# Sixteen gathers of layer 2 are issued between the two layers of a graph network, and the rows missing from them are filled in from SBUF

**Profile.** How to read it: one execution, slowest core, us unless ns; L and a number is a source line. 1 busy time by engine, 2 the same in 40 slices (tenths; PEclk the granted TensorE clock), 3 DMA queues, 4 the chain that set the end, 5 groups by cost and what they waited for, 6 DMA issues and landing times.

```text
span 2169.0 us, 46027 instructions
## 1 busy us (share of the span) xinstructions
PE 1820.8 (84%) x10541; PEld 1256.1 (58%) x10696; DVE 1438.4 (66%) x5312; ACT 672.2 (31%) x1260; POOL 1578.5 (73%) x1664
## 2 busy tenths in 40 slices
PE   5699898889888788788857888887978888888888
PEld 4366666656565556565634556565655656555556
DVE  6477887767766766676725656666666657666666
ACT  2454454434433444334211122222212212122221
POOL 7777777777777777777267777777777777777771
PEclk9899999999989999999978998899898989989998
DMA  9888998888888888888556666676676666666661
GB/s 312 258 272 277 282 289 280 262 250 260 261 247 263 261 253 256 259 260 251 155 168 191 190 199 205 190 212 198 199 203 194 201 201 199 201 200 199 202 195 44
DMA packets 352069, 487.96 MB, mean 225 GB/s; under 512 B 115187, under 2 KB 217890, under 8 KB 351932
## 3 DMA queue, kind: packets, MB, share of 16 engines
q1 hardware_dynamic: 236515, 248.47, 37.3%
q0 software_dynamic: 78416, 212.84, 33.2%
q10 hardware_dynamic: 37017, 25.40, 3.9%
HBM read 407.69 MB, written 81.38 MB: 225 GB/s over the span
## 4 chain that ended last, share of the span: by engine, by line
POOL 60%; issue 20%; PE 11%; DMA 4%; DVE 2%; ACTq 1%; POOLq 1%; ACT 0%; DVEq 0%; another core or an unknown queue 0%; SPq 0%
POOL xsrc L539 60%; PE pair L845 3%; PE bSC L834 2%; PE pair L797 2%; DMA proj<-xsrc 1%; DMA xsrc<-h_table,idx_slot 1%; DMA xsrc<-x_table,idx_slot 1%; PE pair L814 1%; ACTq L574 1%; PE pair L800 1%; POOLq L534 0%; PE pair L774 0%; PE bXT L789 0%; PE pair L818 0%; PE bXT L879 0%
## 5 line engine op out<-in xcount | busy, mean ns | idle before, releaser
L539 POOL DMA_INDIRECT xsrc<-h_table,idx_slot x824 | 785.0, 953 | 291.4 <-issue 247.8
L539 POOL DMA_INDIRECT xsrc<-x_table,idx_slot x767 | 727.7, 949 | 234.2 <-issue 228.9
L648 ACT ACTIVATE zc<-pair 128x512 f32<-128x512 f32 x416 | 248.4, 597 | 1333.4 <-PE pair L818 722.8
L797 PE MATMUL pair<-edge_in,wts 128*128 128x512 f32 x832 | 490.8, 673 | 19.5 <-DMA window<-proj 19.3
L834 PE MATMUL bSC<-fT,attn_at 128*32 128x128 f32 x3328 | 480.8, 292 | 22.4 <-DVE fT L1253 6.1
L1253 DVE TENSOR_TENSOR fT<-pair,zc 128x512 f32<-128x512 f32 x416 | 285.9, 687 | 301.9 <-ACT zc L648 299.8
L814 PEld LDWEIGHTS pair<-ident,xsrc 128*128 128x128 f32 x1600 | 200.6, 150 | 491.8 <-DMA xsrc<-h_table,idx_slot 215.6
L845 PEld LDWEIGHTS pair<-amat,xsrc 128*128 128x128 f32 x3328 | 431.1, 200 | 62.1 <-issue 50.5
L845 PE MATMUL pair<-amat,xsrc 128*128 128x42 f32 x3328 | 463.8, 292 | 1.8 <-DVE amat L1137 1.5
L814 PE MATMUL pair<-ident,xsrc 128*128 128x128 f32 x1600 | 273.0, 297 | 204.9 <-DMA xsrc<-h_table,idx_slot 116.1
L834 PEld LDWEIGHTS bSC<-fT,attn_at 128*32 128x32 f32 x3328 | 351.1, 116 | 117.4 <-issue 91.6
(11 more groups left out here) (152 smaller groups left out, 1308.1 us busy)
## 6 DMA issues: line engine op xcount, KB each, us to landing
edge_in<-eT SPq DMA_DIRECT2D x208, 256.0 KB
rel_bc<-relrow_g SPq DMA_DIRECT2D x416, 128.0 KB
h1T<-h SPq DMA_DIRECT2D x208, 256.0 KB, 4.2
edge_in<-h1T SPq DMA_DIRECT2D x208, 256.0 KB
stage<-h_table ACTq DMA_DIRECT2D x896, 1.0 KB
window<-proj SPq DMA_DIRECT2D x416, 32.0 KB
xsrc<-h_table,idx_slot POOLq DMA_INDIRECT x824
xsrc<-x_table,idx_slot POOLq DMA_INDIRECT x767
```

The costliest lines, as they stand in the source:

```text
L539: pool.indirect_dma_start(xsrc[b][:, i, 0:width], None, table, bass.IndirectOffsetOnAxis(ap=idx_slot[b][:, i:i + 1], axis=0)).then_inc(L.g ...
L648: nc.scalar.mul(zc[s][:, :], bZ[s][:, :], SLOPE).then_inc(L.z_scaled, 1)
L797: mm(bZ[s][:, :], fij, edge_in[q][:, :], start=True, stop=False)
```

**Starting point.**

| what | value |
|---|---|
| time, median of 3 runs | 2175.8 us (2174.09 to 2177.1) |
| profiled execution, its own time | 2170.85 us |
| profiled execution, its span | 2169.0 us |
| mean granted TensorE clock | 0.922 |
| TensorE matmul busy | 1820.8 us (84%) |
| GpSimd busy | 1578.5 us (73%) |
| VectorE busy | 1438.4 us (66%) |
| ScalarE busy | 672.2 us (31%) |
| chain that ended last | GpSimd 60%, issue 20%, TensorE 11%, DMA 4% |

**Reference program.**

```python
f = (x @ W_ni.T)[src] + (x @ W_nj.T)[dst] + e @ W_fij.T
f = leaky_relu(f, 0.2)
score = f @ attn
a = softmax of score over the edges of one dst
h_out = segment_sum((x @ W_node.T)[src] * a, dst)
# layer 1 gives h0 = relu(h_out) + x and h1 = relu(f) + e
# layer 2 runs on h0 and h1; out = layernorm(x + (h_out2 + x))
```

**Patch.**

`READY` is 5752: the rows that the first 24 slabs have stored. As soon as they are, GpSimd gathers tiles 0 to 15 of layer 2's third chunk, skipping indices from 5752 up. The rows of slabs 24 and 25 stay in SBUF (`near_rows`, `nrows`). In groups 1 to 15 of layer 2, VectorE compares the indices with the nodes of these slabs, TensorE multiplies the result with the rows, and VectorE copies the products over the rows that are missing. Some semaphores are also declared only for the layer that uses them, and where a slab loop ran to slab 24 it is cut one short and that slab is written out. The diff, cut to its core, in the order set-up, SyncE, GpSimd, ScalarE, TensorE, VectorE:

```diff
+EARLY = CH - 2
+READY = EARLY * 2 * NB - LEAD
+SPEC = 16
+NEAR_AT = range(1, SPEC, 2)
...
+        near_idx = flat2[:, (TC - SPEC // 2) * 2 * P:TC * 2 * P].bitcast(i32)
+        near_rows = h1[0][:, :].rearrange("p (b d) -> p b d", b=2)
+        near = [h1[1 + u % 3][:, :].rearrange("p (h e) -> p h e", h=4) for u in range(SPEC)]
...
+        near_bank = [(bX2, bXT)[p % 2][:, :].rearrange("p (i d) -> p i d", i=2) for p in range(SPEC // 2)]
...
                 for c in range(XB + turns * XB, CH):
                     chunk(c, (c + 2) % XB if c + 2 < CH else None)
+                if L.n == 1:
+                    sp.wait_ge(L.z_made, EARLY * GC)
+                    sp.dma_start(idx_slot[XB - 1][:, :], idxC[XB - 1, :, :]).then_inc(idx_in[XB - 1], 16)
...
                     for n in range(GS):
                         load_edges(L2, n, n, narrow)
+                    sp.wait_ge(L.num_made, EARLY * GC)
+                    sp.dma_start(near_idx[:, :], idxE[0:1, :].partition_broadcast(P)).then_inc(near_idx_in, 16)
...
+                        if L.n == 2 and isinstance(c, int) and c == XB - 1:
+                            if g < SPEC // TG:
+                                continue
+                            if g * TG == TC - SPEC // 2:
+                                pool.wait_ge(near_made, SPEC)
...
+            def gather_early():
+                b = XB - 1
+                pool.wait_ge(idx_in[b], (L2.uses_before[b] + 1) * 16)
+                pool.wait_ge(L1.num_made, EARLY * GC)
+                pool.wait_ge(L1.slab_stored, 16 * EARLY)
+                for i in range(SPEC):
+                    pool.indirect_dma_start(
+                        xsrc[b][:, i, :], None, h0_table[0:READY, :],
+                        bass.IndirectOffsetOnAxis(ap=idx_slot[b][:, i:i + 1], axis=0),
+                        bounds_check=READY - 1, oob_is_err=False).then_inc(early_in, 16)
+
             layer(L1)
+            gather_early()
             pool.wait_ge(L1.slab_stored, 16 * CH)
             layer(L2)
...
+            def slab_tile(k):
+                return near_rows if isinstance(k, int) and k == CH - 2 else nrows
...
+                if isinstance(k, int) and k == CH - 2:
+                    act.wait_ge(L.h1_stored[0], 16 * (NG // GS))
...
+                        if L.n == 2 and isinstance(c, int) and c == XB - 1 and g < SPEC // TG:
+                            pe.wait_ge(fixed, (g + 1) * TG)
...
+                def near_products(p):
+                    pe.wait_ge(near_made, 2 * p + 2)
+                    if p == 0:
+                        pe.wait_ge(L1.ni_copied, CH)
+                        pe.wait_ge(L1.rows_copied, CH)
+                        pe.wait_ge(L1.low, CH)
+                    if p == 1:
+                        pe.wait_ge(L1.h_made, CH)
+                    if p >= 2:
+                        pe.wait_ge(fixed, 2 * p - 2)
+                    for i in range(2):
+                        for h in range(4):
+                            nb = slab_at(CH - 2 + h // 2)[1]
+                            rows = (near_rows, nrows)[h // 2]
+                            last = mm(near_bank[p][:, i, :], near[2 * p + i][0:nb, h, :], rows[0:nb, h % 2, :],
+                                      start=h == 0, stop=h == 3)
+                        last.then_inc(fix_made, 1)
...
+                def find_missing():
+                    b = XB - 1
+                    dve.wait_ge(idx_in[b], (L2.uses_before[b] + 1) * 16)
+                    v.tensor_scalar(missing[:, :], idx_slot[b][:, 0:SPEC], float(READY), None, ALU.is_ge
+                                    ).then_inc(missing_made, 1)
+                    dve.wait_ge(node_made, 4)
+                    dve.wait_ge(near_idx_in, 16)
+                    for q in range(1, GS):
+                        dve.wait_ge(L1.h1_stored[q], 16 * (NG // GS))
+
+                def make_near(u):
+                    shape = (P, 4, P)
+                    if u >= 3:
+                        dve.wait_ge(fix_made, u - 2)
+                    v.tensor_tensor(near[u], near_idx[:, u * P:(u + 1) * P].unsqueeze(1).broadcast_to(shape),
+                                    node_of[:, :].unsqueeze(2).broadcast_to(shape), ALU.is_equal
+                                    ).then_inc(near_made, 1)
+
+                def fill_missing(p):
+                    if p == 0:
+                        dve.wait_ge(early_in, 16 * SPEC)
+                        dve.wait_ge(missing_made, 1)
+                    dve.wait_ge(fix_made, 2 * p + 2)
+                    for i in range(2):
+                        u = 2 * p + i
+                        v.copy_predicated(xsrc[XB - 1][:, u, :], missing[:, u:u + 1].broadcast_to((P, 2 * P)),
+                                          near_bank[p][:, i, :]).then_inc(fixed, 1)
...
+                        if not one and static and n in NEAR_AT:
+                            make_near(n - 1)
+                            make_near(n)
...
+                        if not one and static and n - 1 in NEAR_AT:
+                            fill_missing(n // 2 - 1)
```

More of the change, by code:

```diff
@@ L54, in __init__ @@
         self.dst_in = sem(f"dst_in{n}")
-        self.xt_made = sem(f"xt_made{n}")
-        self.xt_copied = sem(f"xt_copied{n}")
+        self.xt_made = sem(f"xt_made{n}") if h1_out is not None else None
+        self.xt_copied = sem(f"xt_copied{n}") if h1_out is not None else None
         self.gap_made = sem(f"gap_made{n}") if h1_out is not None else None
@@ L75, in __init__ @@
         self.h_made = sem(f"h_made{n}")
-        self.proj_made = sem(f"proj_made{n}")
+        self.proj_made = sem(f"proj_made{n}") if h1_out is not None else None
         self.rows_made = sem(f"rows_made{n}")
[L78 to L87, removed]
+        self.rows_copied = sem(f"rows_copied{n}") if h1_out is not None else None
+        self.high = sem(f"high{n}") if h1_out is not None else None
+        self.rest = sem(f"rest{n}") if h1_out is not None else None
+        self.middle = sem(f"middle{n}") if h1_out is not None else None
+        self.low = sem(f"low{n}") if h1_out is not None else None
+        self.var_made = sem(f"var_made{n}") if h1_out is None else None
+        self.std_made = sem(f"std_made{n}") if h1_out is None else None
+        self.norm_made = sem(f"norm_made{n}") if h1_out is None else None
+        self.out_made = sem(f"out_made{n}") if h1_out is None else None
+        self.ni_copied = sem(f"ni_copied{n}") if h1_out is not None else None
         self.slab_stored = sem(f"slab_stored{n}")
[L89 to L92, removed]
+        self.line_in = sem(f"line_in{n}") if h1_out is None else None
+        self.rows_in = sem(f"rows_in{n}") if h1_out is None else None
+        self.aided_in = sem(f"aided_in{n}") if h1_out is None else None
+        self.proj_stored = sem(f"proj_stored{n}") if h1_out is not None else None
 class Parts:
@@ L130, in above, with program @@
         eng.wait_ge(sem, value)
-def program(nc, eT, xT, xrows, idxC, idxR, dstT, dstC, dst8, ends, w_fij1, w_ni1, w_nj1, w_node1, attn1,
+def program(nc, eT, xT, xrows, idxC, idxR, idxE, dstT, dstC, dst8, ends, w_fij1, w_ni1, w_nj1, w_node1, attn1,
             w_fij2, w_ni2, w_nj2, w_node2, attn2, out):
@@ L197, in program @@
         xsrc = [sb(f"xsrc{b}", [P, TC, 2 * P]) for b in range(XB)]
+        node_of = sb("node_of", [P, 4], i32)
+        missing = sb("missing", [P, SPEC], i32)
         idx_slot = [sb(f"idx_slot{b}", [P, TC], i32) for b in range(XB)]
@@ L283, in program @@
         less_made = sem("less_made")
+        early_in = sem("early_in")
+        near_idx_in = sem("near_idx_in")
+        node_made = sem("node_made")
+        missing_made = sem("missing_made")
+        near_made = sem("near_made")
+        fix_made = sem("fix_made")
+        fixed = sem("fixed")
         rel8_made = sem("rel8_made")
@@ L476, in layer @@
                     sp.wait_ge(L.z_made, NG)
-                    for c in range(XB):
+                    for c in range(XB - 1):
                         sp.dma_start(idx_slot[c][:, :], idxC[c, :, :]).then_inc(idx_in[c], 16)
@@ L488, in layer @@
                     slab_load(L, 0)
-                    with sp.Fori(1, CH - 1) as k:
+                    with sp.Fori(1, CH - 2) as k:
                         slab_load(L, k)
+                    slab_load(L, CH - 2)
                     slab_load(L, CH - 1)
@@ L590, in slab_copies @@
                 above(act, L.slab_stored, k * 16)
+                rows = slab_tile(k)
+                if isinstance(k, int) and k == CH - 2:
+                    act.wait_ge(L.h1_stored[0], 16 * (NG // GS))
                 act.wait_ge(L.rows_made, k + 1)
-                nc.scalar.copy(nrows[0:nb, :, 0:P], bXT[0:nb, 0:2 * P].rearrange("p (b d) -> p b d", d=P)
+                nc.scalar.copy(rows[0:nb, :, 0:P], bXT[0:nb, 0:2 * P].rearrange("p (b d) -> p b d", d=P)
                                ).then_inc(L.rows_copied, 1)
                 act.wait_ge(L.proj_made, k + 1)
```

(54 more changed lines are left out.)

**Estimate beforehand.** GpSimd's gather issue in layer 2 was taken to bound the kernel: 2175.8 us before, minus 20.0 for sixteen gathers moved, plus 1.0 for added traffic, gives 2156.8, predicted as 2157 us, range 2150 to 2170.

**Effect.** Faster: a run takes 0.71% less time than it did.

| | before | after |
|---|---|---|
| median, measured together (8 runs each) | 2174.55 us (2172.51 to 2177.1) | 2158.15 us (2156.66 to 2164.54) |
| ratio, 95% interval | | 0.9929, 0.9918 to 0.9939 |
| profiled execution, its span | 2169.0 us | 2154.2 us |
| mean granted TensorE clock | 0.922 | 0.928 |

A forecast was written before the change was run, and what follows sets the result against it.

The forecast's parts named there:

- In layer 2 the last gather sets the end: Layer 2: GpSimd issues one gather every 1.25 us and sets the pace, so its last gather determines when the kernel ends.
- Minus 20.0 us for sixteen gathers: Layer 2: sixteen gathers fewer after the idle time between the layers, worth minus 20.0 us.
- TensorE recovers its 18.5 us from slack: Layer 2: 128 added TensorE instructions of 0.144 us, 18.5 us in all, recovered from 29 us of slack per 200.
- The strongest way to the other side: Layer 2: TensorE does not catch up, its 18.5 us and waits come on top, about 2197 us; chance of slower 0.09.
- The early gathers start near 1065.7 and end near 1085.7, 4 us before the hole closes: Between the layers: store 23 issued at 1062.46, 3.2 us to the first early gather, then sixteen gathers taking 20 us.
- the reserve of 4 us: Between the layers: the early gathers were to end 4 us before GpSimd's 40.56 us idle time closes.
- 1 us for everything: Between the layers: 1 us added for the 1 MB index broadcast and 2 MB of gathered rows delaying loads or stores.

**Why the prediction was right, and where three of its steps missed.**

**The main cause.** In layer 2 GpSimd issues a gather every 1.257 us without a pause, and the kernel ends some 45 us after its last gather, before the change and after. The change puts sixteen of these gathers into time in which GpSimd stood idle between the layers. That alone is the gain: with the same sixteen gathers, and the filling, put behind the hole (after the last slab's store), the kernel took 2180.19 us, 4.5 us more than before; with eight of them in the hole it took 2165.58 us, 10.1 us less than before; with sixteen, 2158.15 us, 16.4 us less.

**"In layer 2 the last gather sets the end": right.** The last gather started 15.6 us earlier (2109.18 against 2124.79 us) and the end came 14.8 us earlier. GpSimd waited for TensorE only 3.0 us in all of layer 2 before the change and 2.7 us after, never longer than the 0.30 us that lie between two gathers anyway.

**"Minus 20.0 us for sixteen gathers": right in kind.** At 1.257 us they are worth 20.1 us. With the filling left out, so that the rows from 5752 up stay missing, the kernel took 2153.84 us, 21.9 us less than the kernel before measured beside it.

**"TensorE recovers its 18.5 us from slack": the slack was there, but the term was half of what it had to be.** The forecast priced 128 instructions at the 0.144 us of a product 128 columns wide, 18.5 us. The rows are 256 numbers wide (features and their product with `W_ni`), and the 128 instructions took 37.3 us, 0.291 us each. It did no harm only because there was slack for twice the term; nothing in the forecast had checked that, so that part is luck. TensorE ran at 38.3 of 40 us around 1190 us and was back at its old share of 87.3 of 100 us by 1300 us. It paid with waiting for rows, 116.1 down to 79.2 us in the whole execution, 39.3 down to 2.4 us between 1090 and 1300 us. The strongest way to the other side, that it would not catch up and end at 2197 us, did not come about. Its clock, 0.71 before from 1090 to 1130 us and 0.79 after from 1092 to 1132 us, neither gave nor cost: with the gathers put behind the hole TensorE ran at 0.98 from 1132 to 1172 us and the kernel was slow, and with the filling left out it ran at 0.68 from 1092 to 1132 us and the kernel was fast.

**"The early gathers start near 1065.7 and end near 1085.7, 4 us before the hole closes": wrong.** They started at 1070.96 and chunk 0 began at 1092.09 us. The step took the 3.2 us from the last slab's store to the gather behind it, a store issued when the DMA engines were busy 7% (1082 to 1088 us before), and used it for store 23, which is issued among the loads of layer 2's first edges and a broadcast of 1 MB (the DMA engines were busy 61% before and 70% after, from 1058 to 1064 us). There it took 8.6 us to the first early gather. With the broadcast moved behind the last slab's load it took 5.1 us, and 5.1 us again with the filling and its broadcast left out, so 3.5 us were the broadcast's. The issue interval was mis-sized too: from the first early gather to chunk 0 it took 21.1 us instead of 20.0, 1.32 us each, for a gather that checks its indices against a bound. Together they used up the reserve of 4 us and some more. The cost in time was small, since the hole also ends with slab 25: with the broadcast moved, chunk 0 started only 0.7 us earlier and the kernel took 2158.25 us, no different.

**No term for what VectorE's compares do to GpSimd: this is the larger miss.** The forecast added 1 us for everything and priced VectorE at nothing. The sixteen compares of 128x512 made single gathers 0.1 to 1.5 us longer; between chunk 0's first gather and the last one that is 2.4 us more than at the old interval of 1.257 us. The mean gather from 1100 to 1200 us took 959 ns before, 990 after, 953 with the filling left out and 1010 with the compares alone. That such microseconds reach the end, two kernels measured side by side make likely: without the filling 2153.84 us, with the filling and a late broadcast 2158.25 us, 4.4 us more (five runs each, their intervals just overlap). From chunk 0's first gather to the last one they took 1015.30 and 1019.75 us, so the stalls of the second were some 4.5 to 5 us, about twice those of the change, with the same compares.

The Trainium skill, page "SBUF — State Buffer", section "Who interferes with whom", says that a VectorE instruction with two SBUF inputs contends with a GpSimd instruction that reads SBUF, and that one in a 2-port mode, which `tensor_scalar` can enter, contends with any. The trace agrees for the two-input compare: a gather took 2.43 us beside a pair of them, 0.95 otherwise, and six of the seven lengthened gathers of the change end 0.81 to 0.83 us after their pair does, as if held until it is done. That the four-part `tensor_scalar` held a gather up as well, 2.63 us, fits the second half of the sentence; no run here tells in which mode it ran.

**The hole itself: 2.5 us longer in the profiled executions, of which 0.8 is the gathers' overrun.** Whether the rest is the change's stays open. From store 23 to store 25 it took 24.3 us in the one profile before and 25.7 us after; the other six kernels took 24.5 to 25.3 us, 24.5 with the compare split in four and everything else of the change in place, 25.3 with the gathers put behind the hole. Between before and after the difference lies in 32 products of slab 25, which took 5.00 us before and 6.39 us after: TensorE's granted clock from 1076 to 1082 us was 0.86 before, 0.65 after, 0.88 with the compare split, as it fell to its lower level of 1.2 GHz earlier or later in the drain.

```profile
1076.52 5.00 PE L845 MATMUL pair<-amat,xsrc 128*128 128x42 f32 x32 [0.43 <-DVE amat L1137]
```

```profile
1076.44 6.39 PE L896 MATMUL pair<-amat,xsrc 128*128 128x42 f32 x32 [0.43 <-DVE amat L1214]
```

```profile
1076.00:1082.00 6.00, 4.94 (x34) 4.38 (x33) 3.91 (x15) 0.37 (x1) 0.00 (x0) 0.86 0.30 76
```

```profile
1076.00:1082.00 6.00, 5.49 (x31) 5.36 (x30) 3.63 (x14) 0.37 (x1) 4.48 (x6) 0.65 0.55 155
```

How far TensorE lags behind GpSimd at the end of layer 1 also varies: store 23 was issued 14.0 to 17.7 us after layer 1's last gather in the eight profiled executions. One profile of each kernel can't rank differences of 1 to 3 us in this place.

**The sum.** Forecast: -20 + 1 = -19. Measured in the profiled executions: -20.1, +2.4 stalls, +2.5 hole, +0.8 end, -0.4 start, that is -14.8; in the medians -16.4. The mis-sized term is the 1 us for all that is added. That 2157 us lies so near 2158.15 is in part luck: the sum started from 2175.8 us, where the eight runs give 2174.55, and the gain itself came out 2.6 us smaller than forecast.

**What to carry to other kernels.**

Where one engine issues without pause and sets the end, the only gap in its work is worth as much as the work that fits into it, and the price of making that work ready early may be paid by engines that wait anyway. Before filling such a gap to its last microsecond, price the release by a row that was measured in the same traffic: the same kind of store took 3.2 us in quiet and 8.6 us behind other loads. Price a product by its own width: here twice the width took twice the time. And list not only what the new work costs its own engine but what it takes from the engine that sets the end: here 16 short VectorE compares took 2.4 us from GpSimd in one execution, and some 5 us in another with the same compares.

**What the runs showed of the hardware that was not expected.**

- A gather of 128 rows of 1 KB takes 0.95 us of GpSimd with 0.30 us to the next; the form with a bound on its indices takes 1.00 us. It is the same with the gathers in the hole and behind it (1.02 and 1.00 us in the execution with the gathers put late).
- A VectorE compare can hold a gather up until it is done: 2.43 us instead of 0.95 beside two compares of together 1.27 us, and 2.63 us beside eight short ones of together 1.65 us. In the change six of the seven lengthened gathers end 0.81 to 0.83 us after the pair of compares does, so a gather loses what is left of the pair: 0.14 to 0.34 us where it began late in the pair, 1.48 us where it was held for the whole. But a gather that had begun 0.25 to 0.70 us ahead of a pair was left alone six times, and the one held for the whole had begun 0.33 us ahead. What decides between the two was not found.
- A broadcast of 1 MB to 128 partitions, issued 0.7 us ahead of a store from another engine's queue, landed after 7.7 us and delayed the store by 3.5 us.
